# Who issues the twelve stack loads of a batch: SyncE in two blocks, or ScalarE one by one between its activations

**Trace summary.** The page is one execution under the profiler, slowest core; times in us unless marked ns, Lnnn a source line. Parts: engine busy times, 40 slices in busy tenths (PEclk is TensorE's granted clock), DMA queues, the critical chain, the costliest instruction groups (busy, mean ns, idle before and its releaser), DMA issues.

```text
span 1985.2 us, 40485 instructions
## 1 busy us (share of the span) xinstructions
PE 1894.3 (95%) x13956; PEld 1279.1 (64%) x13956; DVE 1398.1 (70%) x5046; ACT 1160.1 (58%) x2346; POOL 1081.0 (54%) x974
## 2 busy tenths in 40 slices
PE   3899999999999999999999999999999999999984
PEld 2566666666666666666666666666666666666652
DVE  3577777777767777777776777777777777776760
ACT  2365656566656666666656556656665666665652
POOL 2355656455566455565555565555556645556641
PEclk9899999999999999999999999999999999999987
DMA  6343545443444434454434354444344443445411
GB/s 137 87 97 76 119 105 110 97 100 87 106 108 108 111 87 103 89 121 105 110 88 100 83 120 105 110 95 100 87 110 107 108 111 87 94 99 110 105 47 45
DMA packets 140179, 197.14 MB, mean 99 GB/s; under 512 B 27049, under 2 KB 80425, under 8 KB 139977
## 3 DMA queue, kind: packets, MB, share of 16 engines
q1 hardware_dynamic: 138648, 193.91, 43.6%
q10 hardware_dynamic: 1328, 0.66, 0.2%
HBM read 52.83 MB, written 18.87 MB: 36 GB/s over the span
## 4 chain that ended last, share of the span: by engine, by line
PE 62%; DMA 14%; ACT 6%; DVE 5%; SPq 4%; POOL 4%; issue 4%; ACTq 0%; POOLq 0%; DVEq 0%
PE unit_ps L380 25%; PE av_ps L460 11%; PE exp_ps L446 10%; PE max_ps L430 7%; DMA rec<-rscratch 7%; PE unit_ps L371 7%; POOL num L752 4%; DMA rscratch<-sums 3%; DMA sums<-av_sb 3%; ACT p_first L525 2%; SPq L332 2%; ACT xa_hi L552 2%; DVE max_ps L607 1%; DVE rot L643 1%; DVE tmp L643 1%
## 5 line engine op out<-in xcount | busy, mean ns | idle before, releaser
L607 DVE CUSTOM_DVE_ANT_0 max_ps<-max_ps,causal 128x128 f32<-128x128 f32 (+3 forms) x2048 | 956.4, 516 | 329.9 <-PE max_ps L430 323.7
L446 PE MATMUL exp_ps<-q_stack,k_stack 64*128 64x256 f32 (+2 forms) x2048 | 540.7, 372 | 22.9 <-ACT p_second L525 13.0
L430 PE MATMUL max_ps<-k_stack,q_stack 62*128 62x256 f32 (+2 forms) x2048 | 536.2, 371 | 7.8 <-DMA k_stack<-parts 5.4
L525 ACT ACTIVATE p_first<-exp_ps 128x512 f32<-128x512 f32 x512 | 285.6, 599 | 236.3 <-PE exp_ps L446 232.0
L446 PEld LDWEIGHTS exp_ps<-q_stack,k_stack 64*128 64x128 f32 x2048 | 296.7, 186 | 192.4 <-ACT p_first L525 49.6
L430 PEld LDWEIGHTS max_ps<-k_stack,q_stack 62*128 62x128 f32 x2048 | 292.4, 186 | 185.9 <-issue 89.9
L525 ACT ACTIVATE p_second<-exp_ps 128x384 f32<-128x384 f32 x512 | 230.1, 489 | 193.2 <-PE exp_ps L446 189.8
L607 DVE DVE_READ_ACCUMULATOR2_ANT mx<- 128x1 f32 x2048 | 287.8, 141 | 0.0
L712 POOL TENSOR_SCALAR_AFFINE_SELECT p_first<-p_first 128x512 f32<-128x512 f32 x128 | 81.8, 639 | 349.1 <-ACT p_first L525 349.1
L525 ACT ACTIVATE p_third<-exp_ps 128x512 f32<-128x512 f32 x256 | 144.4, 591 | 80.3 <-PE exp_ps L446 80.1
L729 POOL TENSOR_TENSOR parts<-rot,parts 128x1024 fp32r<-128x1024 f32 x64 | 152.5, 2383 | 58.8 <-ACT parts L566 58.8
(11 more groups left out here) (136 smaller groups left out, 4441.8 us busy)
## 6 DMA issues: line engine op xcount, KB each, us to landing
q_stack<-parts SPq DMA_DIRECT2D x192, 256.0 KB, 5.0
k_stack<-parts SPq DMA_DIRECT2D x192, 256.0 KB, 6.8
x_in<-in_x SPq DMA_DIRECT2D x32, 512.0 KB, 3.8
y<-in_x SPq DMA_DIRECT2D x32, 512.0 KB, 3.8
num<-av_sb SPq DMA_DIRECT2D x256, 64.0 KB
rec<-rscratch SPq DMA_DIRECT2D x32, 512.0 KB, 4.7
out_x<-y SPq DMA_DIRECT2D x32, 512.0 KB, 3.0
q_stack<-negm_hi SPq DMA_DIRECT2D x128, 8.0 KB
```

Of the source, the lines that this page charges most:

```text
L430: last = nc.tensor.matmul(max_ps[:, t % MAX_BANKS, 2 * P * a:2 * P * a + keys], q_stack[par][rows, slot, P * qt:P * qt + P], k_stack[par][ ...
L446: last = nc.tensor.matmul(exp_view(u)[:, h, :], k_stack[par][rows, slot, P * kt:P * kt + P], q_stack[par][rows, slot, q0:S], start=True, s ...
L525: nc.scalar.activation(p_of[kt][:, h0:h0 + heads, :], view, ACT.Exp, scale=DK ** -0.5).then_inc(exp_done, 1)
L607: last = nc.vector.tensor_tensor_reduce(out=max_ps[:, t % MAX_BANKS, col:col + keys], in0=max_ps[:, t % MAX_BANKS, col:col + keys], in1=ca ...
```

**Timings so far.**

| | before |
|---|---|
| median of 3 runs | 1991.18 us (1985.02 to 1993.66) |
| the profiled execution, its own time | 1987.21 us |
| its span in the profile | 1985.2 us |
| granted TensorE clock | 0.98 |
| TensorE busy (matmul) | 1894.3 us, 95% |
| VectorE busy | 1398.1 us, 70% |
| ScalarE busy | 1160.1 us, 58% |
| GpSimd busy | 1081.0 us, 54% |
| packets of SyncE's DMA queue (q1) | 193.91 MB, 43.6% of 16 engines |

**Reference program.**

```python
def _reference(x, ...):
    xn = _layernorm(x, axis=-1)
    # attention
    Q, K, V = xn @ Wq.T + bq, xn @ Wk.T + bk, xn @ Wv.T + bv      # split in 16 heads of 16
    Q, K = _rope(Q, pos), _rope(K, pos)
    scores = einsum('bhqd,bhkd->bhqk', Q, K) / sqrt(16), causal
    attn = softmax(scores) @ V
    # feed forward
    xr = mu_r * xn + (1.0 - mu_r) * xn_prev
    xk = mu_k * xn + (1.0 - mu_k) * xn_prev
    ffn = sigmoid(xr @ W_r.T) * (square(relu(xk @ W_k.T)) @ W_v.T)
    return x + attn @ Wo.T + bo + ffn
```

**Patch.** The block in SyncE's program that issued the loads (after two waits for the high part, and one more for the low part) is gone. ScalarE's program gets the twelve issues, each at a number of its own in `LOAD_AT`: those of Q at 836 to 894, those of K at 1138 to 1196, with the same waits ahead of the first high and the first low copy. The copies themselves, their sizes, sources and targets, and the order of everything else on each engine are the same. The loads of K were at 1437 in SyncE's order, those of Q at 869.

```diff
-    "split_q_lo": 1043, "load_q": 869, "rope_add_k": 1135, "split_k": 1134, "split_k_lo": 1138, "load_k": 1437,
+    "split_q_lo": 1043, "rope_add_k": 1135, "split_k": 1134, "split_k_lo": 1138,
...
+LOAD_AT = [[836, 846, 856, 866, 884, 894], [1138, 1148, 1158, 1168, 1186, 1196]]
...
+        def rows_of(stack, r, slot, slots):
+            return stack[r:P:8, slot:slot + slots, :].rearrange("r h t -> r (h t)").bitcast(F32)
...
@@ SyncE
-            def load_terms(stack, part, terms, loaded):
-                for term in terms:
-                    for ab in range(2):
-                        sp.dma_start(rows_of(stack, 2 * term + ab, 0, SLOTS), parts[:, part, ab, :].bitcast(F32)).then_inc(loaded, 16)
...
-                    for i, (name, stack, hi_terms, lo_terms, loaded) in enumerate((("load_q", q_stack, (0, 2), (1,), q_loaded),
-                                                                                   ("load_k", k_stack, (0, 1), (2,), k_loaded))):
-                        if (n := batch_at(AT[name], b, s)) is not None:
-                            own = stack[parity_at(AT[name], par)]
-                            sp.wait_ge(exp_full, past(EXPS * NG * (n - 1)))
-                            sp.wait_ge(qk_hi, 2 * n + i + 1)
-                            load_terms(own, 0, hi_terms, loaded)
-                            sp.wait_ge(qk_lo, 2 * n + i + 1)
-                            load_terms(own, 1, lo_terms, loaded)
...
@@ ScalarE
+                    for i, (stack, terms, loaded) in enumerate(((q_stack, (0, 2, 1), q_loaded), (k_stack, (0, 1, 2), k_loaded))):
+                        for j, t in enumerate(LOAD_AT[i]):
+                            if (n := batch_at(t, b, s)) is not None:
+                                if j == 0:
+                                    act.wait_ge(exp_full, past(EXPS * NG * (n - 1)))
+                                    act.wait_ge(qk_hi, 2 * n + i + 1)
+                                if j == 4:
+                                    act.wait_ge(qk_lo, 2 * n + i + 1)
+                                nc.scalar.dma_start(rows_of(stack[parity_at(t, par)], 2 * terms[j // 2] + j % 2, 0, SLOTS),
+                                                    parts[:, j // 4, j % 2, :].bitcast(F32)).then_inc(loaded, 16)
```

More of the change, by code:

```diff
@@ L87 @@
 COPY_AT = [[2391], [2589], [2853], [2989]]
-GROUP_TABLES = (MAX_AT, TURN_AT, M_AT, HIGH_AT, LOW_AT, SEND_AT, EXP_PE_AT, EXP_AT, MASK_AT, AV_AT, COPY_AT)
+GROUP_TABLES = (MAX_AT, TURN_AT, M_AT, HIGH_AT, LOW_AT, SEND_AT, LOAD_AT, EXP_PE_AT, EXP_AT, MASK_AT, AV_AT, COPY_AT)
 STEPS = sorted({t % SPAN for t in list(AT.values()) + [t for table in GROUP_TABLES for row in table for t in row]})
@@ L276, in _ @@
                 sp.dma_start(raw_of(n), w.rearrange("p c d -> p (c d)")).then_inc(w_in, 16)
-            def rows_of(stack, r, slot, slots):
-                return stack[r:P:8, slot:slot + slots, :].rearrange("r h t -> r (h t)").bitcast(F32)
             def lane_rows(stack, r, slot, slots):
                 return stack[r:P:LANE, slot:slot + slots, :].rearrange("r h t -> r (h t)").bitcast(F32)
-            def load_terms(stack, part, terms, loaded):
-                for term in terms:
-                    for ab in range(2):
-                        sp.dma_start(rows_of(stack, 2 * term + ab, 0, SLOTS), parts[:, part, ab, :].bitcast(F32)).then_inc(loaded, 16)
             def prepare():
```

**After the run.** Change in run time: +3.6%.

With ScalarE issuing the twelve loads the kernel takes 2065.31 us (median of 4 runs, 2064.92 to 2071.02). The kernel before took 1992.42 us beside it (median of 4 runs). The ratio is 1.0364, with a 95% interval from 1.0340 to 1.0388: slower, by 73 us.

What follows compares the result with a forecast made beforehand. TensorE, busy 95% of the span, was taken as the bound. Remainders of 1.3 us (Q) and 2.5 us (K) made 3.8 us a batch, 118 us over 31 batches; 40 us of it was counted, giving 2031 us, range 1993 to 2072 us.

Steps and rivals of the forecast that it cites:

- SyncE's freed time: On SyncE, taking away 12 issues frees about 7 us per batch, most of it waiting time already.
- the 104 waits: On TensorE: it already waits 104 times for the first kind of exponentials, so ScalarE's slack is thin.
- 1.3 us at most: Q half on ScalarE: what remains of six issues, 3.6 us, after 2.3 us of waiting for TensorE.
- this subtraction: Q half on ScalarE: 3.6 us of issues less 2.3 us of waiting for TensorE leaves 1.3 us.
- The 1.53 us: Q half: one of two ScalarE waits for TensorE, together 2.3 us, expected to take in issue time.
- The 0.81 us: Q half: the other ScalarE wait for TensorE in the 2.3 us expected to take in issue time.
- the share of a third to a half: Whole batch: part of 118 us of added ScalarE time that reaches TensorE, about 1.3 us a batch, 40 us in all.
- the larger remainder: K half on ScalarE: 3.6 us of issues meet 1.1 us of waiting for TensorE; 2.5 us remain.
- the thinnest place: On ScalarE, three issues in a row ahead of the V read and attention sums' copy: slack thinnest; no separate size.
- The other side: On ScalarE: issues cost nothing and loads leave earlier, about 1978 us; faster by over 0.5% was given 0.12.

**Why the prediction had the direction and the range, and was wrong in where the loss sits.**

**The cause.** The change made the kernel 73 us slower (1992.42 to 2065.31 us, ratio 1.0364) through the places of four of the twelve loads in ScalarE's order. All four are loads of Q, in the stretch of a batch from ScalarE's high split of Q to that of K, called the Q half here. The first load waits until TensorE has read the old contents of the stack for the last time, and it and the second stood ahead of the last two exponentials of that old batch, of which the first was ready; the two loads of the low part stood, with a third, ahead of the V read, ScalarE's read of V from PSUM. TensorE needed the banks that these activations empty. With the first two loads moved behind the old batch's last exponentials, and the two of the low part behind the V reads, ScalarE issuing all twelve as before, the kernel took 1985.51 us, ratio 1.0020 (1.0001 to 1.0038) to the kernel before the change. With only the first of these moves the ratio was 1.0215 (2028.91 us), with only the second 1.0250 (2032.52 us).

**Right: TensorE is the bound and ScalarE the way to it.** The prediction argued that SyncE's freed time is worth little, that an issue of 0.60 us adds to ScalarE, and that a late exponential stalls TensorE. After the change TensorE waited 36.8 us for the old batch's last exponentials and 28.7 us for the V read, against 0.8 and 1.1 us before. Issues took 0.58 us (Q) and 0.62 us (K) on ScalarE. SyncE's freed time was worth nothing that is seen: with all twelve issues on ScalarE at better places the kernel was no faster than before the change (1.0020). One row was read as more than it is: the 104 waits, 49.6 us, that the prediction took for TensorE's are those of its weight loads, which run beside matmuls. The matmuls waited for these exponentials 5 times before the change, 2.9 us in all.

**Right: an issue can run beside an activation.** After the change the second Q issue starts at 1004.52 and an exponential at 1004.50; three issues that start at 1008.22, beside an exponential of 0.60 us, hold the next activation until 1010.22, so the first was free and the other two were paid. The Trainium skill, "Perfetto Trace Analysis", section "DVE / Act Engine Instruction (TENSOR_ADD, Activation, etc)", has it that the sequencer pushes an activation into a wait queue and is then ready for the next instruction; this trace agrees.

**Wrong: the Q half was taken to lose 1.3 us at most, and lost 2.7.** The prediction set six issues, 3.6 us, against 2.3 us (0.81 + 1.53) in which ScalarE waited for TensorE, and counted a third to a half of the remainder. Measured, the Q half grew from 16.36 to 19.10 us. The step that failed is this subtraction, which took no account of where the issues stand in ScalarE's order. The 1.53 us had no issue in them: two issues stood ahead of that stretch and four behind it, and ScalarE still waited 1.48 us there. With the first two issues moved into it, the exponential behind them started 4.56 us behind the split of Q, against 4.55 us before the change and 5.89 us with it. The 0.81 us could not take the first issue, because that issue waits itself, and for the same matmul as the exponential ahead of which the 0.81 us lie. The prediction put it at 0.60 us, without its wait and without the ready exponential behind it. In the profile that load shows as 0.54 us, and yet ScalarE stands idle for 1.72 us; the wait has no bar of its own. With that wait alone added to the kernel before, and no issue, the time was 1997.46 us (ratio 1.0061, 1.0030 to 1.0093), and TensorE waited 17.5 us in all (0.55 us a batch) for the exponential behind it. The Trainium skill, "Perfetto Trace Analysis", section "DMA Instruction — HWDGE (DVE, Sync)", states that the profiled window of a DMA issue begins when all its semaphores are satisfied; that agrees with 0.54 us shown of 1.72 us idle.

**Wrong: the share of a third to a half was wrong for both halves.** It was used as one number for the batch. In the Q half nearly all of the lateness reached TensorE: the first V read came 2.89 us later behind the split of Q, and the half grew by 2.74 us. In the part from the split of K on, where the prediction saw the larger remainder (2.5 us of 3.8), next to none did. With the K loads alone on ScalarE the kernel took 1980.82 us, ratio 0.9982 (0.9958 to 1.0006). TensorE's waits for the first exponentials of a group grew there from 2.9 to 19.2 us, but those for the second ones fell from 13.0 to 1.0 us. ScalarE's wait for the attention output, which comes a few operations behind the K loads, fell from 62.3 to 27.0 us; that idle time stood outside the window in which the prediction counted it. The two errors had opposite signs. Their sum, 40 us against the measured 73, kept the time inside the stated range (1993 to 2072 us) near its upper end, and that was luck more than argument.

**Foreseen: the V read.** The prediction named three issues in a row ahead of the V read as the thinnest place. It was one of the two: with two of the three moved away from it the Q half went from 19.10 to 17.94 us and the ratio from 1.0364 to 1.0250.

**The other side** was that issues on ScalarE cost nothing, and that the loads leave earlier. At other places the issues do cost next to nothing (ratio 1.0020), so this was a fair rival; it failed on where the change put them. The loads did not leave earlier: the first of Q started 2.13 us behind the split of Q in both kernels, the first of K 1.14 us behind the split of K before the change and 1.45 us after it (medians).

**Still open.** What makes the single long turns was not isolated: in 8 of 28 batches before the change the part from the split of K to the next split of Q took 43.7 to 44.4 us in place of 42.2, and in none after it. Nor was the cause of the longer issues: the fourth K issue took 1.14 us in the batch looked at, with no other issue beside it.

**What to carry to other kernels.**

Price a DMA issue on a compute engine as its wait plus its bar, and look for the instruction behind it: place it behind whatever work is ready and whose consumer is the bottleneck, and ahead of a wait that the engine has anyway. Here one issue beside a running activation was free and a second in a row was paid; twelve of them cost 0.2% at good places and 3.6%, 73 us, at bad ones. Idle time of an engine can take an issue only if the issue stands in that stretch in the engine's order and is not waiting for the same thing. A wait that was harmless on one queue isn't on another, and this holds for the queue of SyncE as well: with the loads issued by SyncE at the numbers of the change, ahead of a send of 8 KB that TensorE needed, the kernel took 2332.27 us.

**What the runs showed of the hardware that was not expected.**

- A DMA issue on ScalarE runs beside the activation issued ahead of it (bars at 1004.52 and 1004.50), but an activation that stands behind the issue in ScalarE's order starts 0.1 us after the issue's end (issues from 1008.22 for 1.89 us, V read at 1010.22).
- The issues cost the same on both queues: medians of 0.600 and 0.608 us on SyncE's, 0.582 and 0.620 us on ScalarE's. The copies landed no later from a second queue (median 5.7 us before, 5.0 us after), and the two queues together took 23.0% + 18.4% of the 16 DMA engines, against 43.6% and 0.2% before. The Trainium skill, "DMA: Bandwidth & Descriptors", section "Issuing engines are not separate DMA queues", says that DMAs of all issuing engines run on the same 16 DMA engines and interleave; nothing here speaks against it.
